# Slice attention in an audio tower: token sums taken transposed in column groups, norm by a second product, keys on GpSimd, sums from a ninth column

## The chip, the cores and the metric

One Trainium2 chip, one of its cores. The metric is device time in microseconds of one launch that does the whole computation; smaller is better.

## The reference

The input is 32 sequences of 750 tokens with 64 features. Half of the tokens are selected (375), and four layers follow, each added to its input: attention with relative positions, a mixture of 8 experts, slice attention (`_L1_attn_ref`), and an attention with 4 heads and 4 query experts (`_L1_ffn_ref`). The change touches slice attention alone. Cut to what matters (B 32, T 375, C 64, H 8 heads, D 8 per head, G 64 slices):

```python
tmp_x = (x_q @ W_in + b_in).reshape(B, T, H, D).transpose(0, 2, 1, 3)
slice_weights = softmax((tmp_x @ W_slice + b_slice) / temperature, axis=-1)   # B H T G
slice_norm = slice_weights.sum(axis=2)                                        # B H G
slice_ = einsum('bhnc,bhng->bhgc', tmp_x, slice_weights)
token = slice_ / (slice_norm[:, :, :, None] + 1e-05)
q, k, v = token @ W_q + b_q, token @ W_k + b_k, token @ W_v + b_v
attn = softmax(q @ k.swapaxes(-2, -1) / sqrt(D), axis=-1)
out = einsum('bhgc,bhng->bhnc', attn @ v, slice_weights)
return out.transpose(0, 2, 1, 3).reshape(B, T, C) @ W_out + b_out
```

`x_q` is the layer norm of the running activations h.

## The kernel before, in words

The kernel has five stages, one after the other: scoring (`score_tokens`), selection and first attention (`select_attend`), experts (`experts`), slices (`slices`) and query experts (`query_experts`). The slices stage shares a block with the start of the last stage: the early steps of query experts run in the last rounds of slices.

In the slices stage a sequence's 375 tokens are three tiles of 125 (`NT`), its 8 heads four pairs (`PS`), and a pair has 128 rows of slices (2 heads of 64). The stage is a software pipeline of 32 sequences plus a fill and a drain. In round r each engine runs a list written out by hand (the `step` functions at L1736, L1851 and L2018): the first part of sequence r, the next of r-1, then r-2, r-3 and r-4. An engine executes its list strictly in order and waits on semaphores; each wait is a count of finished sequences.

The path of one sequence:

- VectorE copies h and takes mean and variance (`norm.start`, L1234 to L1242); GpSimd takes the root (`norm.take_root`, L1248 and L1250); VectorE applies them (`norm.apply`, L1258); TensorE transposes (L1267), ScalarE keeps the result.
- TensorE takes the logits of the slice weights, a tile at a time (`logits`, L1641), and the head tokens (`tokens`, L1648). VectorE takes the maximum per head (`negate_max`, L1922 and L1924), ScalarE the exponentials into `E` (`exps`, L1803).
- VectorE sums the exponentials (`sum_up`, L1929) and inverts the sums (`invert`, L1935), spreads them into `rwide` (`widen`, L1941, three copies) and scales the tokens by them into `tin`, with the inverse sum itself as a ninth column (`divide`, L1952 and L1954).
- TensorE transposes `E` pair by pair (`turn_weights`, L1658) and `rwide` (`turn_sums`, L1720), and takes the sums over tokens (`gather_slices`, L1670): `E` is the stationary operand, 125 tokens by 128 slices, and 18 columns of `tin` are moved, 3 tiles for each of 4 pairs. The result has slices on the partitions; the ninth column of a head is its slice norm.
- VectorE takes from it the normalised tokens (`slice_tokens`, L1962 to L1967) into `tok`; TensorE transposes `tok` (`turn_tokens`, L1680); VectorE copies it to `tokT` and adds its halves to `bothT` (`turned_tokens`, L1976 to L1978), and spreads `bothT` to the block keys (`own_keys`, L1983).
- TensorE takes queries and values (`project`, L1684 and L1685) and the scores of all heads (`scores`, L1691); VectorE takes their maximum and subtracts it (`shift`, L1989 and L1991), ScalarE takes exponentials into `EA`, TensorE transposes them (`turn_attention`, L1697), ScalarE keeps them.
- VectorE sums `EA` and inverts (`attention_sums`, L1997 and L1998). TensorE multiplies by the values (`attend`, L1703), VectorE divides (`attended`, L2007) into `OB`.
- TensorE spreads the result over the tokens (`spread`, L1712): four pairs, each with 32 stationary columns in a column group of its own and 375 moved columns. VectorE multiplies by the transposed inverse sums (`out`, L2017), TensorE projects (`project_out`, L1726), VectorE adds to h (`add`, L2023).

A float32 product shows as two records in the trace, a transpose as one.

The order of a round around the change. TensorE: attend(r-3), turn_weights(r-2, 3), norm transpose(r), turn_tokens(r-2), spread(r-3), turn_weights(r-1, 0), logits, tokens, project(r-2), turn_weights(r-1, 1), logits, scores(r-2), turn_sums(r-1), logits, project_out(r-3), first half of gather_slices(r-1), turn_attention(r-2), turn_weights(r-1, 2), second half of gather_slices(r-1). VectorE: norm.start(r), add(r-4), negate_max(r-1, 0), attention_sums(r-3), norm.apply(r), slice_tokens(r-2), attended(r-3), sum_up(r-1), turned_tokens(r-2), invert(r-1), negate_max(r, 1), own_keys(r-2), widen and divide(r-1), out(r-3), shift(r-2), negate_max(r, 2). GpSimd: take_root(r), and in rounds 1 to 4 one part of the clearing of buffers of the last stage (`q.clear`); after the rounds the first steps of query experts, `leave_rest` and `other_parts` (L2991 to L2996), whose results are moved by DMA.

A transfer of constants (`fconst`) and one of packed weights (`weights`) are issued in the scoring stage. A matrix product with a column group (32 columns) is used elsewhere too: in `weigh_values` of the first attention (L639), four heads with 32 stationary columns and 125 moved columns.

## Time and profile before

| what | value |
| --- | --- |
| time, median of 3 runs (lowest, highest) | 3182.33 us (3175.29, 3184.69) |
| the profiled execution: its time, its span | 3183.66 us, 3181.9 us |
| TensorE matmul busy | 2969.3 us, 93% of the span |
| VectorE busy | 2585.7 us, 81% |
| ScalarE busy | 1806.3 us, 57% |
| GpSimd busy | 1307.3 us, 41% |
| mean granted TensorE clock | 0.953 of full speed |
| slices stage, from its first products to its last | 1517 to 1985 us of the span |

The profile is one execution; the sums of the prediction are made against that execution. Its page divides the span in 40 slices of 80 us; the granted clock is full in nearly all of them but those of the slices stage. The chain that ended last is given by engine: PE 34%, DVE 13%, the rest small, as shares of the span (the chain is not attributed to a line everywhere). In the slices stage it runs mostly over TensorE lines. Times within the trace are counted from the start of the span.

### The profile page before, as it was taken

How to read it: one execution, taken by the hardware profiler on the slowest of the kernel's cores; microseconds unless marked ns; L12 is line 12 of the kernel's file. 1: busy time of each engine (PE TensorE's matmuls, PEld its weight loads, DVE VectorE, ACT ScalarE, POOL GpSimd, SP SyncE). 2: the span in 40 equal slices, each digit the busy share in tenths (PEclk: the TensorE clock that was granted, in tenths of full speed). 3: DMA queues.
4: the chain of work that ended last, by engine and by line, in shares of the span. 5: the costliest groups of instructions: out<-in, count | busy, mean ns of one | idle time of the engine just before them, and what ended most of it. 6: DMA issues, size and time to landing. Idle time of an engine off the chain costs nothing.

```text
span 3181.9 us, 72607 instructions
## 1 busy us (share of the span) xinstructions
PE 2969.3 (93%) x24964; PEld 2136.3 (67%) x24964; DVE 2585.7 (81%) x7699; ACT 1806.3 (57%) x4484; POOL 1307.3 (41%) x1368
## 2 busy tenths in 40 slices
PE   0699999999999979999799999999999999999995
PEld 0488888888888844444577777666666666666663
DVE  4788888888888658887778886688888888888873
ACT  0255555555555535555567775466666666666662
POOL 1435353545454324443100001356555555555542
PEclk9999999999999979999778988899999999999996
DMA  4100000000000000000000001432332233233210
GB/s 149 37 22 17 23 16 23 16 23 16 23 16 16 2 1 1 1 1 1 1 1 2 1 1 19 54 42 41 50 50 42 44 50 46 42 50 50 42 23 4
DMA packets 69714, 84.24 MB, mean 26 GB/s; under 512 B 19592, under 2 KB 64968, under 8 KB 68968
## 3 DMA queue, kind: packets, MB, share of 16 engines
q1 hardware_dynamic: 68328, 79.20, 13.8%
q8 instruction: 205, 3.36, 0.5%
q14 instruction: 157, 1.29, 0.2%
q10 hardware_dynamic: 1024, 0.39, 0.1%
HBM read 29.93 MB, written 3.17 MB: 10 GB/s over the span
## 4 chain that ended last, share of the span: by engine, by line
PE 34%; DVE 13%; POOL 2%; issue 2%; ACT 1%; DMA 0%; SPq 0%; POOLq 0%; DVEq 0%; ACTq 0%
PE psum L2310 4%; PE psum L2296 3%; PE psum L2324 3%; PE psum L2283 3%; PE psum L1641 3%; PE psum L2347 3%; DVE qe_top L2763 3%; PE psum L1670 2%; PE psum L1658 2%; POOL qe_root L3013 2%; DVE qe_y L2741 1%; PE psum L1712 1%; PE psum L1703 1%; PE psum L2259 1%; DVE qe_fo L2741 1%
## 5 line engine op out<-in xcount | busy, mean ns | idle before, releaser
L2763 DVE TENSOR_REDUCE qe_top<-psum 125x1 f32<-125x375 f32 (+2 forms) x896 | 499.4, 596 | 102.5 <-PE psum L2283 101.2
L2570 ACT ACTIVATE qe_E<-psum 125x375 f32<-125x375 f32 (+1 forms) x896 | 454.7, 531 | 210.7 <-PE psum L2283 203.7
L2283 PE MATMUL psum<-bconst 125*125 125x125 bf16 (+2 forms) x1792 | 466.5, 260 | 0.0
L606 PE MATMUL psum<-Q,K 96*125 96x125 f32 (+3 forms) x2304 | 404.4, 311 | 0.5 <-ACT E L817 0.4
L606 PEld LDWEIGHTS psum<-Q,K 96*125 96x125 f32 (+1 forms) x2304 | 334.5, 189 | 24.5 <-issue 1.2
L1156 POOL TENSOR_TENSOR Q<-rot 64x375 f32<-64x375 f32 (+1 forms) x256 | 305.7, 1213 | 71.5 <-DVE rot L957 59.4
L2310 PE MATMUL psum<-qe_Q,qe_K 97*125 97x375 bf16 (+2 forms) x1536 | 316.6, 284 | 5.2 <-DMA qe_Q<-qe_maxT 2.4
L817 ACT ACTIVATE E<-psum 125x500 f32<-125x500 f32 x384 | 226.2, 589 | 165.2 <-PE psum L626 163.9
L2296 PE MATMUL psum<-qe_K,qe_Q 96*125 96x375 bf16 (+2 forms) x1536 | 308.6, 282 | 3.3 <-DVE qe_top L2763 3.1
L812 ACT CAST half_scores<-psum 125x250 bf16<-125x250 f32 x384 | 140.6, 366 | 221.9 <-PE psum L611 194.8
L2283 PEld LDWEIGHTS psum<-bconst 125*125 125x125 bf16 x1792 | 248.6, 139 | 11.4 <-issue 7.7
L2310 PEld LDWEIGHTS psum<-qe_Q,qe_K 97*125 97x125 bf16 x1536 | 168.7, 137 | 125.4 <-issue 74.5
L987 DVE TENSOR_REDUCE mx<-psum 125x1 f32<-125x250 f32 x384 | 159.2, 415 | 95.4 <-PE psum L619 91.5
L2324 PE MATMUL psum<-qe_E,qe_v_aug 125*32 125x375 f32 (+2 forms) x3072 | 235.8, 386 | 0.8 <-ACT qe_E L2570 0.5
L916 DVE SCALAR_TENSOR_TENSOR counted<-s_row,s_loc,bconst 125x750 bf16<-125x750 f32 x192 | 231.3, 1205 | 5.8 <-DMA s_row<-scores 5.3
L2296 PEld LDWEIGHTS psum<-qe_K,qe_Q 96*125 96x125 bf16 x1536 | 171.7, 139 | 88.3 <-DVE qe_top L2763 61.4
L2991 POOL TENSOR_TENSOR qe_rest<-qe_rest,qe_parts 128x375 f32<-128x375 f32 x96 | 93.5, 975 | 305.7 <-ACT qe_rest L2551 280.5
L1164 POOL TENSOR_TENSOR x_left<-x_gated,x_three 125x384 f32<-125x384 f32 x32 | 29.3, 916 | 453.6 <-ACT x_three L768 453.6
L1569 POOL TENSOR_TENSOR x_prob<-fconst,x_shifted 125x24 f32<-125x24 f32 x32 | 133.1, 4161 | 165.8 <-DVE x_shifted L1486 165.8
L1803 ACT ACTIVATE s_E<-psum,s_neg_top 125x64 f32<-125x64 f32 x768 | 168.5, 340 | 6.9 <-DVE s_neg_top L1924 6.2
L1248 POOL TENSOR_TENSOR sn_rstd<-sn_mean_var,fconst 125x3 f32<-125x3 f32 x32 | 6.2, 192 | 401.3 <-DVE sn_mean_var L1242 401.3
L982 DVE TENSOR_TENSOR most<-psum,half_scores 125x250 bf16<-125x250 f32 x384 | 156.9, 409 | 16.7 <-ACT half_scores L812 16.1
(341 smaller groups left out, 7255.1 us busy)
## 6 DMA issues: line engine op xcount, KB each, us to landing
qe_Q<-qe_parts SPq DMA_DIRECT2D x192, 187.5 KB, 4.6
s_row<-scores SPq DMA_DIRECT2D x32, 366.2 KB
qe_K<-qe_parts SPq DMA_DIRECT2D x192, 46.9 KB, 4.5
x_tokens<-x SPq DMA_DIRECT2D x32, 187.5 KB
x_chunks<-x SPq DMA_DIRECT2D x4, 750.0 KB
E<-x SPq DMA_DIRECT2D x4, 750.0 KB
out<-qe_hout SPq DMA_DIRECT2D x32, 93.8 KB
weights<-weights_in SPq DMA_DIRECT2D x1, 2363.5 KB, 24.4
```

The lines of the kernel that those rows point to most:

```text
L606: nc.tensor.matmul(out[:, first * TP:(first + n) * TP].rearrange("p (o q) -> p o q", o=n), t.K[0:rows(h), par, h, jt * TP:(jt + 1) * TP], ...
L817: nc.scalar.activation(t.E[:, slot(par, u)], bank[0:TP, 5 + u % 3, 0:4 * TP], ACT.Exp, scale=scale).then_inc(e_done, 1)
L916: nc.vector.scalar_tensor_tensor(t.counted[:], t.s_row[:, par, :], t.s_loc[:, c:c + 1], B("tie")[:, c, :], ALU.subtract, ALU.is_ge, accum_ ...
L987: nc.vector.tensor_reduce(t.mx[:, u:u + 1], bank[0:TP, 4, 0:2 * TP], AX, ALU.max).then_inc(max_found, 1)
L1156: last = nc.gpsimd.tensor_tensor(t.Qb(par)[at:at + D, h, part, 0:cols], t.rot[at:at + D, p, 2 * part, 0:cols], t.rot[at:at + D, p, 2 * par ...
L1803: last = nc.scalar.activation(E[:, par, it, h * G:(h + 1) * G], bank[0:TP, 2 + it, h * G:(h + 1) * G], ACT.Exp, bias=neg_top[:, it * HS + ...
L2283: return nc.tensor.matmul(out, B("ident_b")[0:TP, 0:TP], rhs, start=False, stop=True, skip_group_check=True)
L2296: nc.tensor.matmul(out[:, i * cols:(i + 1) * cols], Q[0:RS, slot, h * EE + e, it * TP:(it + 1) * TP], K[0:RS, slot, h, 0:cols], start=i == ...
L2310: nc.tensor.matmul(out[:, i * cols:(i + 1) * cols], K[:, slot, h, jt * TP:(jt + 1) * TP], Q[:, slot, h * EE + e, jt * TP:S], start=i == 0, ...
L2324: last = nc.tensor.matmul(bank[32 * h:32 * h + 32, 0, jt * TP:S], v_aug[:, slot, jt, 32 * h:32 * h + 32], E[:, e % 2, a:a + cols], start=j ...
L2570: nc.scalar.activation(E[:, e % 2, a:a + width], bank[0:TP, 4 + n % 2, 0:width], ACT.Exp).then_inc(e_done, 1)
L2763: nc.vector.tensor_reduce(dst, src, AX, ALU.max).then_inc(m_read, 1)
```

## The change

- The stationary and the moved operand of `gather_slices` change places. Now 32 columns of `tin` (two heads of nine, the rest zero) are stationary and `E` is moved, 128 columns; the four pairs go to four column groups, so the result is already transposed: 9 rows for each head, slices in columns 0 to 127 of the bank.
- A second set of products with the same `E` has `rwide`, the spread inverse sums, as its stationary operand: the slice norm then stands at each of a head's rows, in columns 128 to 255. There are 48 records in a round in place of 24. Tiles 0 and 1 are taken in the first place, tile 2 in the second.
- `tok`, `turn_tokens` and `turned_tokens` are gone. `slice_tokens` adds a constant to the norms (1e-5, or 3e38 where the other head's slices stand), takes the reciprocal of 128 by 128, and multiplies, straight into `tokT`.
- `own_keys` goes to GpSimd, after `take_root`, with the sum of the halves.
- `widen` is one copy of 216 elements in place of three of 64, and waits for `sl_ready`; `divide` is one product of 216 elements with `rwide`, and waits for `rwide_ready` in place of `sl_ready`. `t_in` has a ninth column of ones.
- `attention_sums` is gone: the values have a ninth column of ones, so `attend` gives the sums too, and `attended` starts with a reciprocal of them.
- Block constants, `MB`, `keys` and `kq` have 128 rows in place of 72. The constants grow by 185 columns, the weights by 116 (of 128 rows, 4 bytes each).
- At the end of the slices stage `q.take_norm_root(0, 0)` of GpSimd is in round 32, ahead of its `own_keys`; in rounds 1 to 4 `q.clear` comes after `own_keys`.

```diff
@@ tensor
-            def gather_slices(b, par, half):
-                if half == 0:
+            def gather_slices(b, par, tiles):
+                if 0 in tiles:
                     pe.wait_ge(tin_ready, b + 1)
                     pe.wait_ge(rT_kept, b + 1)
-                flat = tin[:].rearrange("p (t h) d -> p t (h d)", t=NT)
-                for p in (2 * half, 2 * half + 1):
-                    for it in range(NT):
-                        last = nc.tensor.matmul(bank[:, 7, p * 2 * DS1:(p + 1) * 2 * DS1],
-                                                E[:, par, it, p * 128:(p + 1) * 128],
-                                                flat[:, it, p * 2 * DS1:(p + 1) * 2 * DS1],
-                                                start=it == 0, stop=it == NT - 1)
-                if half == 1:
+                for it in tiles:
+                    for at, columns in ((0, tin), (128, rwide)):
+                        for p in range(PS):
+                            last = nc.tensor.matmul(bank[32 * p:32 * p + 32, 7, at:at + 128], columns[:, it * PS + p, :],
+                                                    E[:, par, it, p * 128:(p + 1) * 128], start=it == 0 and at == 0, stop=it == NT - 1,
+                                                    skip_group_check=True)
+                if NT - 1 in tiles:
                     last.then_inc(sl_ready, 1)
-
-            def turn_tokens(b):
-                pe.wait_ge(tok_ready, b + 1)
-                wait(pe, OB_ready, b)
-                nc.tensor.transpose(bank[:, 5, 0:128], tok[:], F("ident")).then_inc(tok_turned, 1)
             def project(b):
                 pe.wait_ge(tokT_ready, b + 1)
+                wait(pe, OB_ready, b)
                 nc.tensor.matmul(bank[0:R, 5, 0:128], MB[:], tokT[:], start=True, stop=True)
-                nc.tensor.matmul(bank[:, 5, 128:128 + PS * DS], tokT[:], W("wv_s"), start=True,
+                nc.tensor.matmul(bank[:, 5, 128:128 + PS * DS1], tokT[:], W("wv_s"), start=True,
                                  stop=True).then_inc(kqv_ready, 1)
@@ vector
             def widen(b):
                 own.wait(dve)
                 wait(dve, r_turned, b)
-                for it in range(NT):
-                    last = nc.vector.tensor_copy(
...
-                last.then_inc(rwide_ready, 1)
+                wait(dve, sl_ready, b)
+                nc.vector.tensor_copy(rwide[:, :, 0:2 * DS1].rearrange("p a (h d) -> p a h d", h=2),
+                                      rsum[:].rearrange("p (a h o) -> p a h o", h=2, o=1)
+                                      .to_broadcast((TP, NT * PS, 2, DS1))).then_inc(rwide_ready, 1)
             def divide(b):
                 dve.wait_ge(t_kept, b + 1)
-                wait(dve, sl_ready, b)
-                nc.vector.tensor_tensor(tin[:, :, 0:DS], t_in[:].rearrange("p (a d) -> p a d", d=DS),
-                                        r.to_broadcast((TP, NT * HS, DS)), ALU.mult)
-                nc.vector.tensor_copy(tin[:, :, DS:DS1], r).then_inc(tin_ready, 1)
+                dve.wait_ge(rwide_ready, b + 1)
+                nc.vector.tensor_tensor(tin[:, :, 0:2 * DS1], t_in[:].rearrange("p (a h) d -> p a (h d)", h=2),
+                                        rwide[:, :, 0:2 * DS1], ALU.mult).then_inc(tin_ready, 1)
             def slice_tokens(b):
                 dve.wait_ge(sl_ready, b + 1)
-                wait(dve, tok_turned, b)
...
-                own.link(dve, nc.vector.reciprocal(rnorm[:], rnorm[:]))
...
-                last.then_inc(tok_ready, 1)
-            def turned_tokens(b):
...
                 wait(dve, kqv_ready, b)
                 wait(dve, keys_ready, b)
-                nc.vector.tensor_copy(tokT[:], bank[0:R, 5, 0:128])
-                own.link(dve, nc.vector.tensor_copy(bothT[:], bank[0:R, 5, 0:G]))
-                nc.vector.tensor_tensor(bothT[:], bothT[:], bank[0:R, 5, G:128], ALU.add).then_inc(tokT_ready, 1)
-            def own_keys(b):
...
+                own.link(dve, nc.vector.tensor_tensor(rnorm[:], bank[:, 7, 128:256], F("norm_add"), ALU.add))
+                own.link(dve, nc.vector.reciprocal(rnorm[:], rnorm[:]))
+                nc.vector.scalar_tensor_tensor(tokT[:], bank[:, 7, 0:128], F("one_add"), rnorm[:], ALU.add,
+                                               ALU.mult).then_inc(tokT_ready, 1)
-            def attention_sums(b):
...
             def attended(b):
-                own.wait(dve)
                 dve.wait_ge(o_ready, b + 1)
                 wait(dve, out_ready, b)
-                o = bank[:, 5, 0:PS * DS].rearrange("p (a d) -> p a d", a=PS)
+                o = bank[:, 5, 0:PS * DS1].rearrange("p (a d) -> p a d", a=PS)
+                own.link(dve, nc.vector.reciprocal(sumA[:], o[:, :, DS]))
@@ gpsimd
+            def own_keys(b):
+                pool.wait_ge(tokT_ready, b + 1)
+                wait(pool, s_ready, b)
+                own.link(pool, nc.gpsimd.tensor_tensor(bothT[:], tokT[:, 0:G], tokT[:, G:2 * G], ALU.add))
+                nc.gpsimd.tensor_tensor(keys[:], F("own_pair"),
+                                        bothT[:].rearrange("p (o g) -> p o g", o=1).to_broadcast((R, PS, G)),
+                                        ALU.mult).then_inc(keys_ready, 1)
             def step(r, par):
                 if alive(r, nb):
                     norm.take_root(pool, r)
+                if isinstance(r, int) and r == nb:
+                    q.take_norm_root(0, 0)
+                if alive(r - 2, nb):
+                    own_keys(r - 2)
                 if isinstance(r, int) and 1 <= r < 5:
                     pool.wait_ge(norm.root, r + 1)
+                    wait(pool, keys_ready, r - 1)
                     q.clear(r - 1)
             rounds(pool, step, LAGS, own_x[2], nb)
-            q.take_norm_root(0, 0)
```

## Rows read from the trace of the kernel before

**Rows 1.** The chain that ended last, TensorE pieces of slices: start us, us, what.

```profile
1666.51 0.89 PE psum L1703 x8
...
1668.11 0.30 PE psum L1680
1668.41 0.77 PE psum L1712 x8
1669.18 0.47 PE psum L1658 x3
...
1674.92 1.30 PE psum L1670 x12
...
1677.02 1.25 PE psum L1670 x12
1678.28 0.89 PE psum L1703 x8
...
1950.68 0.90 PE psum L1703 x8
```

**Rows 2.** Busy time by stretch: PE, PEld, DVE, ACT, POOL, then PEclk, DMA, GB/s.

```profile
1666.00:1679.00 13.00, 12.98 (x100) 10.48 (x100) 12.21 (x48) 10.55 (x44) 1.04 (x2) 1.00 0.01 2
1679.00:1683.00 4.00, 4.00 (x21) 2.24 (x21) 3.28 (x9) 1.70 (x6) 0.00 (x0) 0.57 0.01 2
...
1605.00:1633.00 28.00, 27.55 (x116) 20.12 (x115) 15.65 (x53) 10.59 (x40) 1.04 (x2) 0.53 0.00 1
```

**Rows 3.** Timeline of VectorE in one round at full clock: start us, us, instruction.

```profile
1663.90 0.22 DVE L1242 BATCH_NORM_AGGREGATE sn_mean_var<-sn_stats 125x2 f32<-125x6 f32 x2
...
1665.08 0.68 DVE L1997 TENSOR_REDUCE s_sumA<-s_EA 128x4 f32<-128x512 f32 x1
...
1665.91 0.76 DVE L1258 TENSOR_SCALAR sn_xn<-sn_h_loc,sn_mean_var,sn_rstd 125x64 f32<-125x64 f32 x3
1666.58 0.33 DVE L1962 TENSOR_SCALAR s_rnorm<-psum 64x4 f32<-64x4 f32 x2
...
1667.58 0.39 DVE L2007 TENSOR_TENSOR s_OB<-psum,s_sumA 64x32 f32<-64x32 f32 x2
...
1673.17 0.42 DVE L1989 TENSOR_REDUCE s_topA<-psum 128x4 f32<-128x256 f32 x1 [0.22 <-PE psum L1691]
```

**Rows 4.** Timeline of TensorE in the first attention, a product in column groups and what follows.

```profile
703.75 1.07 PE L639 MATMUL psum<-E,v_aug 125*32 125x125 f32 x32
704.74 0.92 PE L582 MATMUL psum<-weights,xT 96*125 96x128 f32 x6
```

**Rows 5.** Groups of VectorE instructions: count | busy us, mean ns | idle before.

```profile
L368 DVE RECIPROCAL gate<-gate 125x192 f32<-125x192 f32 x1 | 1.4, 1353 | 0.0
...
L2772 DVE RECIPROCAL qe_rs<-qe_tok 125x48 f32<-125x48 f32 x32 | 14.5, 454 | 26.5 <-ACT qe_tok L2581 26.5
...
L1998 DVE RECIPROCAL s_sumA<-s_sumA 128x4 f32<-128x4 f32 x19 | 3.4, 178 | 0.7
...
L1991 DVE TENSOR_TENSOR s_shA<-psum,s_topA 128x256 f32<-128x256 f32 x32 | 13.6, 424 | 1.1
```

**Rows 6.** Timeline of VectorE at the first sequence: the wait for GpSimd's root.

```profile
1524.94 0.21 DVE L1242 BATCH_NORM_AGGREGATE sn_mean_var<-sn_stats 125x2 f32<-125x6 f32 x2
1526.46 0.76 DVE L1258 TENSOR_SCALAR sn_xn<-sn_h_loc,sn_mean_var,sn_rstd 125x64 f32<-125x64 f32 x3 [1.31 <-POOL sn_rstd L1250]
```

**Rows 7.** Group of GpSimd products with 192 elements: count | busy, mean ns | idle.

```profile
L3014 POOL TENSOR_TENSOR qe_rooted<-qe_root,qe_gamma 125x192 f32<-125x192 f32 x64 | 32.7, 511 | 5.0
```

**Rows 8.** Timelines of GpSimd and VectorE in round 4, a clearing beside the norm.

```profile
1559.97 3.84 POOL L2978 MEMSET qe_K<- 1x4500 bf16 x1
...
1560.16 3.78 DVE L1258 TENSOR_SCALAR sn_xn<-sn_h_loc,sn_mean_var,sn_rstd 125x64 f32<-125x64 f32 x3
```

**Rows 9.** Timeline of GpSimd at the end of slices, first step of query experts.

```profile
1966.57 0.89 POOL L2991 TENSOR_TENSOR qe_rest<-qe_rest,qe_parts 128x375 f32<-128x375 f32 x1 [17.09 <-ACT qe_rest L2551]
```

**Rows 10.** DMA issues of the page: KB, us from issue to landing.

```profile
weights<-weights_in SPq DMA_DIRECT2D x1, 2363.5 KB, 24.4
```

More of the change, by code:

```diff
@@ L38 @@
 EPS2 = 1e-8
+FAR = 3e38
 BIG = -1e30
@@ L1702, in attend @@
                 for p in range(PS):
-                    last = nc.tensor.matmul(bank[:, 5, p * DS:(p + 1) * DS], EAT[:, p * 128:(p + 1) * 128],
-                                            vals[:, p * DS:(p + 1) * DS], start=True, stop=True)
+                    last = nc.tensor.matmul(bank[:, 5, p * DS1:(p + 1) * DS1], EAT[:, p * 128:(p + 1) * 128],
+                                            vals[:, p * DS1:(p + 1) * DS1], start=True, stop=True)
                 last.then_inc(o_ready, 1)
@@ L1744, in step @@
                     norm.turn(pe, r)
-                if two:
-                    turn_tokens(b2)
                 if three:
@@ L1897, in vector @@
             own.up(nc.vector.memset(OB[:], 0.0))
-            own.up(nc.vector.memset(tok[:], 0.0))
+            own.up(nc.vector.memset(tin[:], 0.0))
+            own.up(nc.vector.memset(t_in[:], 1.0))
             own.up(nc.vector.memset(one_row[:], 0.0))
             own.wait(dve)
-            owned = tok[:, 0:R].rearrange("p (a e) -> p a e", a=PS)
-            for hh in range(2):
-                at = hh * DS1 + DS
-                own.up(nc.vector.memset(owned[hh * G:(hh + 1) * G, :, at:at + 1], 1.0))
-            own.up(nc.vector.memset(rwide[:, :, 127:128], 1.0))
+            for it in range(NT):
+                own.up(nc.vector.memset(rwide[:, it * PS + PS - 1, 31:32], 1.0))
             own.link(dve, nc.vector.tensor_copy(one_row[96:128, :], F("ident")[96:128, 127:128]))
@@ L1960, in slice_tokens @@
-                for hh in range(2):
-                    rows = slice(hh * G, (hh + 1) * G)
-                    last = nc.vector.tensor_scalar(rnorm[rows, :], sl[rows, :, hh * DS1 + DS], 1e-5, None, ALU.add)
-                own.link(dve, last)
-                own.link(dve, nc.vector.reciprocal(rnorm[:], rnorm[:]))
-                for hh in range(2):
-                    rows, cols = slice(hh * G, (hh + 1) * G), slice(hh * DS1, hh * DS1 + DS)
-                    last = nc.vector.tensor_tensor(owned[rows, :, cols], sl[rows, :, cols],
-                                                   rnorm[rows, :].rearrange("p (a o) -> p a o", o=1)
-                                                   .to_broadcast((G, PS, DS)), ALU.mult)
@@ L1992, in shift @@
                                         .to_broadcast((128, PS, G)), ALU.subtract).then_inc(shA_ready, 1)
[L1994 to L1998 removed]
             def attended(b):
[L2001 removed]
                 dve.wait_ge(o_ready, b + 1)
                 wait(dve, out_ready, b)
[L2004 removed]
+                o = bank[:, 5, 0:PS * DS1].rearrange("p (a d) -> p a d", a=PS)
+                own.link(dve, nc.vector.reciprocal(sumA[:], o[:, :, DS]))
                 for hh in range(2):
                     rows = slice(hh * G, (hh + 1) * G)
[L2007 removed]
+                    last = nc.vector.tensor_tensor(OB[rows, :, hh * DS1:hh * DS1 + DS], o[rows, :, 0:DS],
                                                    sumA[rows, :].rearrange("p (a o) -> p a o", o=1)
@@ L2034, in step @@
                     negate_max(b1, 0)
-                if three:
-                    attention_sums(b3)
                 if zero:
@@ L2046, in step @@
                     sum_up(b1, 1 - par)
-                if two:
-                    turned_tokens(b2)
                 if one_:
@@ L2052, in step @@
                     negate_max(r, 1)
-                if two:
-                    own_keys(b2)
                 if after(0):
```

82 lines of the change are left out of this document (40 added, 42 removed).

## The prediction

> **What bounds the kernel now.** I read the page's slices first: the granted clock is full almost everywhere but in the slices stage, so that stage is limited by something of its own. The chain of waits there [rows 1] is TensorE from end to end. Between two starts of attend (L1703) lie 11.77 us in the round shown (1666.51 to 1678.28), and no gap. Over 22 rounds (1666.51 to 1950.68, 284.17 us) the mean is 12.92 us. The difference of 1.15 us is clock: the busy times by stretch [rows 2] show a clock of 1.00 from 1666 to 1679 and 0.57, that is mostly the lower level of 1.2 GHz, in the 4 us after it. What TensorE did just before that fall was the two halves of the gather, 24 records with 18 moved columns each in 2.55 us, and the first of attend, with 8 moved columns in the code [rows 1].
>
> Is TensorE the only bound at full clock? The timeline of VectorE [rows 3] says no. It has hardly a gap either (it waits 0.22 us at L1989), and a loop runs through both engines: slice_tokens 1666.58 to 1667.58 (1.00), attended until 1667.97 (0.39), turn_tokens and the way to spread until 1668.41 (0.44), TensorE from spread through scores until shift starts at 1673.17 (4.76), and VectorE from shift to the next slice_tokens, 5.18, which makes 11.77. Both TensorE's own list and this loop take the whole round, so a gain on TensorE alone is not paid out. That is the main point of this forecast.
>
> **TensorE's own list.** Gone: turn_tokens 0.30 and the old gather 1.30 + 1.25 [rows 1]. In comes a gather of 48 records, each with 32 stationary and 128 moved columns, four column groups side by side. The nearest row is L639, the same form with 125 columns: 32 records in 0.99 us until the next line starts [rows 4]. Tiles 0 and 1 are 32 records (1.01 us at 128 columns), tile 2 is 16 (0.51 and some 0.05 to enter). Leaving column groups costs too: the transposes behind spread take 0.47 us for three [rows 1]; I add 0.1 for each of the two places. That makes 1.7 to 1.8, and the list is 11.77 - 0.30 - 2.55 + 1.75 = 10.7 us.
>
> Bounds of the gather: 1.5 below (the rate of L639 and nothing else); above, 48 records at the 0.106 us of an old one (2.55 / 24), 5.1 us, if the groups did not overlap. I take the low end, since L639 has the very form. The Trainium skill, TensorEngine Tiling (Array Packing), section Performance Considerations, says that each matmul has an overhead of about 60 cycles, and its section Tiling Modes that a change of mode drains the engine; by these 48 records would cost 1.2 us more at 2.4 GHz as an estimate, and nearly nothing would be won by the swap; the trace does not agree for this form, its 32 records take 31 ns each.
>
> **The loop, step by step.**
> - slice_tokens was 1.00 with tiny tiles. Now an addition of 128 by 128 from PSUM, a reciprocal, and a product from PSUM. Additions: between 0.16 (half of the 0.33 for two of four elements, [rows 3]) and 0.42 (256 elements, L1991, [rows 5]); I take 0.29. The reciprocal is the dear one: 454 ns for 48 elements and 1353 for 192 [rows 5], so 6.24 ns for each element, and 954 ns for 128. With links of 0.04, and the next instruction starting 0.07 before the product's end, 0.33 + 0.99 + 0.22 = 1.54, up by 0.54.
> - attended starts with a reciprocal of four elements, 0.18 [rows 5] and a link: up by 0.22, for it waits for attend and can't be done ahead as before.
> - turn_tokens out of the way: down by 0.30.
> - attention_sums with its reciprocal, 1665.08 to 1665.91 [rows 3]: down by 0.83. But it covered the wait for GpSimd's root. The norm can start 1.52 us after its last aggregate starts (1524.94 to 1526.46, [rows 6]); here that is 1663.90 + 1.52 = 1665.42, and VectorE would now be there at 1665.08: 0.34 of waiting comes back.
> - turned_tokens, own_keys, one widen and one divide less: they lie behind sum_up, in the stretch where VectorE ends by waiting for scores; off the loop, worth nothing, and cover for the rest.
>
> New loop: 11.77 + 0.54 + 0.22 - 0.30 - 0.83 + 0.34 = 11.74 us. At full clock the round stays as it is. TensorE has 10.7 us of work in it and waits some 1.0 us ahead of spread, for OB; the late one next is VectorE's reciprocal.
>
> **Own keys on GpSimd.** Two products of 64 and 256 elements; a product of 192 takes 0.51 [rows 7], one of 375 0.89 [rows 9]; as an estimate 0.3 + 0.65 and a link, 1.0 us, at most 1.4 (twice 0.51 for the second). From tokT to scores lie attended (0.61) and nearly the whole 4.76: 4.9 us of cover. Cost nothing. It does not delay the next root, which comes 9 us later. ScalarE's list is unchanged but for four more columns.
>
> **Clock.** The stretch before the fall held 24 records of 18 columns. They are replaced by records of 128 columns. In its place stands a wait of 1.0 us, next to attend. I take that the clock falls in one of seven rounds. A fall costs 4 us times 0.43 = 1.7 us [rows 2], all of it on the loop: 0.25 a round, so 12.0 us a round. Bounds: none (11.74) and one in each round (13.45). Gain: 22 x (12.92 - 12.0) = 20 us. The other ten rounds are fill, drain and a stretch of 28 us at a clock of 0.53 [rows 2]; I take half of the gain for each, 4.5 us (0 to 15).
>
> **Single terms.** In round 4 a memset of GpSimd stands beside norm.apply, which takes 3.78 us in place of 0.76 [rows 8, 3]; now own_keys comes first and the memset falls beside sum_up: 3 us gained (0 to 3). At the hand-over GpSimd's first leave_rest, at 1966.57 [rows 9], comes after own_keys of the last sequence, which needs the last gather: up to 4 us later, some of it hidden by the queue of DMAs behind it; +1.5 (0 to 4). Memsets of tin and t_in, and 154 KB more of constants, which are 1.6 us at the rate of the weights (2363.5 KB in 24.4 us, [rows 10]) if nothing hides them: +1 (0 to 2).
>
> **Sum.** -20 - 4.5 - 3 + 1.5 + 1 = -25. Against the profiled execution (3183.7, of which the span is 3181.9) this is 3158.7; that execution is 1.3 above the median, so I predict 3157 us.
>
> **The rivals.**
> - A, the reciprocal chain is shorter than I make it (or the wait for the root is), so that TensorE's list bounds, with a full clock: 10.9 a round, 2.0 x 22 = 44, half for ten more, 10: 3127 us. For it: the list is 10.7. Against: 6.24 ns an element comes from two rows. 14%.
> - B, the clock falls as often as now: the excess of 1.15 stays, 12.9 a round, and only single terms are left: 3180 us. For it: a wait beside attend leaves the engine as idle as the narrow gather did. 18%.
> - C, the other side: that wait ahead of spread makes the clock fall in every round, 11.74 + 1.7 = 13.45; 22 x 0.53 = 12, and 2.5 for the rest: 3196 us. It decides from two falls in three rounds on ((12.92 - 11.74) / 1.7). For it: the wait stands right beside attend, whose products move nine columns, and the engine is then idle for longer than it was ahead of the fall in [rows 2]. 12%. [...] The fall shown here came with no wait at all [rows 1], so the rows bear it out only in part.
> - D, the column groups do not overlap with 128 columns and alternating stationary tiles: a gather of 5.1, a list of 14.0, 1.1 x 32 = 35: 3217 us. Against: L639 [rows 4]. 3%.
>
> **How the numbers follow.** My case has 53%, A 14%: faster 0.67. B: same 0.18. C and D: slower 0.15. About 0.3%, 9.5 us, is what a measurement of this kernel can tell from no change. The range goes from a little under A to between B and C, 3122 to 3190; my case alone spans 3145 to 3172.
>
> **What the profile would show.** L1670 at 48 records, about 1.0 and 0.6 us at full clock; over 3 us says D. The reciprocal of 128 by 128 at 0.95 us. TensorE idle ahead of L1712, released by s_OB, about 1.0 us a round; none says A. Starts of L1703 11.7 us apart where the clock is 1.00. Stretches at the lower clock in one of seven rounds; in every second round says B, in each says C. norm.apply waiting some 0.3 us for the root. The forecast is wrong if rounds at full clock differ from 11.7 by over 0.4 us, or if the clock goes the other way.

## The result, and the profile after

| | before | after |
| --- | --- | --- |
| median, 20 runs each (lowest, highest) | 3183.59 us (3173.58, 3194.35) | 3171.45 us (3155.48, 3180.75) |
| ratio, 95% interval | | 0.9959 (0.9946 to 0.9971) |
| the profiled execution: time, span | 3183.66, 3181.9 | 3173.8, 3172.0 |
| mean granted clock | 0.953 | 0.957 |

The change makes the kernel faster by 12 us, 0.4%. Forecast were 25 against the median of the three runs shown; 3171 lies within the range of 3122 to 3190, and the sign is right. The size is half. Nearly everything that the forecast says of a round at full clock came out to a tenth of a microsecond or better; what it says of the clock did not.

The page of after, its busy line and the granted clock over 40 slices:

```profile
PE 2932.4 (92%) x25700; PEld 2081.3 (66%) x25700; DVE 2556.8 (81%) x7380; ACT 1798.0 (57%) x4484; POOL 1341.8 (42%) x1432
...
PEclk9899999999999989999898887899999999999996
```

TensorE and VectorE each lost work, 37 and 29 us of it, and the span fell by 9.9. Most of the slices with a low clock are still those of the slices stage.

The timeline of TensorE in two neighbouring rounds of after: start, duration, instruction, and in brackets the idle time ahead and what ended it.

```profile
1713.57 0.42 PE L1682 MATMUL psum<-s_E,s_tin 125*32 125x128 f32 x8
...
1714.58 0.66 PE L1704 MATMUL psum<-fconst,s_EA 128*128 128x128 f32 x4
...
1715.49 0.43 PE L1682 MATMUL psum<-s_E,s_tin 125*32 125x128 f32 x8
1715.73 0.40 PE L1682 MATMUL psum<-s_E,s_rwide 125*32 125x128 f32 x8
1716.09 1.06 PE L1710 MATMUL psum<-s_vals,s_EAT 128*128 128x9 f32 x8
...
1718.81 0.52 PE L1719 MATMUL psum<-s_ET,s_OB 128*32 128x375 f32 x4 [0.97 <-DVE s_OB L1979]
...
1727.29 0.42 PE L1682 MATMUL psum<-s_E,s_tin 125*32 125x128 f32 x8
1727.53 0.40 PE L1682 MATMUL psum<-s_E,s_rwide 125*32 125x128 f32 x8
1727.88 1.06 PE L1710 MATMUL psum<-s_vals,s_EAT 128*128 128x9 f32 x8
...
1730.60 1.44 PE L1719 MATMUL psum<-s_ET,s_OB 128*32 128x375 f32 x8 [0.97 <-DVE s_OB L1979]
```

The gather of tiles 0 and 1 is 32 records in 1.01 us (1713.57 to 1714.58), that of tile 2 is 16 in 0.60 us (1715.49 to 1716.09). From one spread (L1719) to the next are 11.79 us; it was 11.77 in [rows 1]. Ahead of each spread TensorE now waits 0.97 us for `OB`, where it never waited before. The first spread runs at full speed, the second, after the same products and the same wait, at half speed: its eight records take 1.44 us. The busy times by stretch (columns as in [rows 2]) show that this is the clock:

```profile
1718.81:1730.60 11.79, 10.82 (x110) 7.77 (x110) 10.33 (x32) 9.08 (x37) 2.10 (x5) 1.00 0.01 2
1730.50:1734.50 4.00, 3.90 (x16) 1.77 (x17) 2.16 (x4) 0.67 (x2) 0.73 (x1) 0.57 0.00 0
1735.00:1744.00 9.00, 8.06 (x92) 6.11 (x90) 7.73 (x29) 8.49 (x35) 1.43 (x4) 1.00 0.01 2
...
1640.00:1930.00 290.00, 269.59 (x2428) 187.83 (x2425) 228.48 (x684) 200.42 (x793) 46.21 (x88) 0.89 0.01 2
```

A full round has a clock of 1.00; the one after it starts with 4 us at 0.57, mostly the lower level of 1.2 GHz, and takes 13.43 us. The same view of the kernel before gives 0.89 as well:

```profile
1640.00:1930.00 290.00, 289.59 (x1944) 221.14 (x1944) 248.64 (x914) 208.15 (x801) 22.90 (x44) 0.89 0.01 1
```

So TensorE's clock in the steady rounds was not improved at all in this execution. Of the 27 rounds from the spread at 1586.44 on, eleven take 11.79 to 11.80 us, ten 13.4 or so with one stretch like the one above, and five take longer, four of them 16.4 (a longer stretch). The one left, the first, takes 13.46 us at full clock, since VectorE makes copies for the last stage in it (L2696 to L2703). So 15 of 27 rounds hold a low stretch; the mean of all is 13.26 us. By the clock records of the trace, the 14 low stretches between 1638 and 1930 us all start between 0.1 us ahead of a spread's start and 0.7 us behind it, at the end of the wait for `OB` or just after it.

The timeline of VectorE in one round of after:

```profile
1662.51 0.76 DVE L1270 TENSOR_SCALAR sn_xn<-sn_h_loc,sn_mean_var,sn_rstd 125x64 f32<-125x64 f32 x3 [0.26 <-POOL sn_rstd L1262]
1663.19 0.29 DVE L1959 TENSOR_TENSOR s_rnorm<-psum,fconst 128x128 f32<-128x128 f32 x1
1663.51 0.95 DVE L1960 RECIPROCAL s_rnorm<-s_rnorm 128x128 f32<-128x128 f32 x1
1664.50 0.35 DVE L1961 SCALAR_TENSOR_TENSOR s_tokT<-psum,fconst,s_rnorm 128x128 f32<-128x128 f32 x1
1664.77 0.17 DVE L1976 RECIPROCAL s_sumA<-psum 128x4 f32<-128x4 f32 x1
1664.97 0.39 DVE L1979 TENSOR_TENSOR s_OB<-psum,s_sumA 64x32 f32<-64x32 f32 x2
1665.39 1.75 DVE L1933 TENSOR_REDUCE s_sum<-s_E 125x24 f32<-125x1536 f32 x1
```

slice_tokens goes from 1663.19 to 1664.77, which is 1.58 us; the reciprocal of 128 by 128 takes 0.95 of them, as worked out from two other widths in [rows 5]. The norm waits 0.26 us for GpSimd's root.

The timelines of GpSimd and VectorE in round 4, where the clearing of `qe_K` stood beside the norm [rows 8]:

```profile
1561.44 0.32 POOL L2049 TENSOR_TENSOR s_bothT<-s_tokT 128x64 f32<-128x64 f32 x1 [2.51 <-DVE s_tokT L1961]
1561.84 0.73 POOL L2050 TENSOR_TENSOR s_keys<-fconst,s_bothT 128x256 f32<-128x256 f32 x1
1562.69 3.84 POOL L2958 MEMSET qe_K<- 1x4500 bf16 x1
...
1561.91 1.75 DVE L1933 TENSOR_REDUCE s_sum<-s_E 125x24 f32<-125x1536 f32 x1
...
1571.68 0.76 DVE L1270 TENSOR_SCALAR sn_xn<-sn_h_loc,sn_mean_var,sn_rstd 125x64 f32<-125x64 f32 x3 [0.32 <-POOL sn_rstd L1262]
```

The clearing now starts under a sum that it does not slow (1.75 us there as in every round), and no norm takes 3.78 us any more. But the clearing is not free. It meets a copy of VectorE later in the same round (the first line; the second is the same copy in a round without a clearing), which takes 1.70 us for 0.28:

```profile
1564.97 1.70 DVE L1944 COPY s_rwide<-s_rsum 125x216 f32<-125x216 f32 x1
...
1710.06 0.28 DVE L1944 COPY s_rwide<-s_rsum 125x216 f32<-125x216 f32 x1
```

That round takes 12.65 us (spreads at 1561.93 and 1574.58) with a full clock, 0.85 us more than a steady one.

Where the 9.9 us of the span came from, by the starts of the 32 spreads (L1712 before, L1719 after): the first comes 3.8 us sooner (1565.75 to 1561.93); the next two rounds give 1.6, the 27 after them 2.7, the last two take 1.3 more, and from the last spread to the end 3.1 are gained. The 2.7 are not a faster steady round. Before, these 27 held one round of 22.2 us, around the stretch from 1605 to 1633 with a clock of 0.53 [rows 2], and their first three together take 9.3 us more than those of after. The other 24 had a mean of 12.96 us before and 13.24 after, 6.6 us more in all: by this pair of executions the steady rounds are a little slower. Both kernels vary from run to run by as much as is at stake here (21 us before, 25 after).

### The profile page after: what moved, and what is told of

Read it like the earlier page. It is cut to its first block, busy times and chain, and to the rows that moved or that the text cites. A ratio compares the mean times of both kernels' runs of the same rounds, so it can differ in the third digit from the quotient of the medians.

```text
span 3172.0 us, 73765 instructions
## 1 busy us (share of the span) xinstructions
PE 2932.4 (92%) x25700; PEld 2081.3 (66%) x25700; DVE 2556.8 (81%) x7380; ACT 1798.0 (57%) x4484; POOL 1341.8 (42%) x1432
## 4 chain that ended last, share of the span: by engine, by line
PE 29%; DVE 16%; POOL 3%; issue 3%; ACT 1%; DMA 0%; DVEq 0%; POOLq 0%; ACTq 0%
PE psum L2290 4%; PE psum L2276 4%; PE psum L2304 3%; PE psum L2263 3%; PE psum L2327 3%; DVE qe_top L2743 3%; PE psum L1653 3%; POOL qe_root L2993 2%; PE psum L1670 1%; PE psum L2239 1%; PE psum L1719 1%; DVE qe_y L2721 1%; DVE s_rnorm L1960 1%; DVE qe_fo L2721 1%; PE psum L2346 1%
## 5 line engine op out<-in xcount | busy, mean ns | idle before, releaser
L2983 POOL TENSOR_TENSOR qe_cT<-qe_cU,qe_nz 128x375 f32<-128x375 f32 x128 | 125.2, 987 | 96.4 <-ACT qe_cU L2555 93.8
```

## The experiments

The theory was that the mechanism at full clock is as forecast, and that the loss sits in the clock alone: TensorE's wait ahead of spread, beside the short records of attend, lets it fall in more than half of the rounds. Rivals: the loop itself or the keys on GpSimd cost more than thought, or any added work on TensorE keeps the clock up, wherever it stands. "Useless products" are 128 by 128 by 128 in float32 into a part of bank 0 that nobody reads. The kernel before ran beside all of these, at a median of 3183.5 us.

**Filling the wait.** After, with four, two and one useless product (`keep_busy(4)`, `(2)`, `(1)`) just ahead of the norm's transposes in the list of TensorE, that is between attend and spread:

```diff
+            def keep_busy(n):
+                for _ in range(n):
+                    nc.tensor.matmul(bank[:, 0, 376:504], F("ident"), F("ident"), start=True, stop=True)
...
+                    keep_busy(4)
                     norm.turn(pe, r)
```

> The changed kernel with four products of no use (128 by 128, float32, some 0.86 us at full clock) on TensorE ahead of the norm transpose, where it now waits for VectorE. Nothing of the computation is left out. Theory (the wait of 0.98 us ahead of spread makes the clock fall, and a fall costs a round 1.6 to 4.6 us): the wait shrinks to 0.1 to 0.2 us, rounds at full clock stay near 11.8 to 11.9 us, and falls in the steady rounds go from 12 in 22 to 4 at most; 3140 to 3155 us, faster than the changed kernel by some 20. Rival (the clock falls for another reason, the column groups or attend alone): as many falls as before, and the useless work is paid where the clock is low; 3170 to 3185 us.

> The changed kernel with two products of no use ahead of the norm transpose where the first experiment had four. Nothing is left out. Theory (the clock falls only if what TensorE does in that stretch is too little, and there is a tipping point): the wait ahead of spread 0.55 us, rounds at full clock 11.8 us, few falls or none: 3135 to 3150 us. Rival (the falls lessen in proportion to the filling): half of the gain of the four, 3150 to 3158 us.

> The changed kernel with one product of no use ahead of the norm transpose, where two and four brought the falls from more than half of the rounds to none. Nothing is left out. Theory (there is a tipping point, and the changed kernel stands just below it): one product, 0.21 us, removes at least three quarters of the falls; 3135 to 3150 us. Rival (a gradual effect): a quarter of the gain of four products, 3160 to 3167 us.

Measured, each against the kernel before: four, 3135.14 us, ratio 0.9839 (0.9818 to 0.986), a little better than the range of its theory; two, 3138.46, 0.9857 (0.984 to 0.9874); one, 3136.96, 0.9855 (0.9839 to 0.9872). Busy times by stretch of the kernel with four:

```profile
1600.00:1700.00 100.00, 99.23 (x979) 72.88 (x980) 87.42 (x258) 77.10 (x300) 17.62 (x34) 1.00 0.01 2
```

and of the one with one:

```profile
1640.00:1900.00 260.00, 243.61 (x2468) 176.30 (x2467) 227.65 (x683) 200.49 (x796) 46.36 (x88) 1.00 0.01 2
```

The timeline of TensorE in the kernel with one:

```profile
1715.57 1.06 PE L1710 MATMUL psum<-s_vals,s_EAT 128*128 128x9 f32 x8
1716.84 0.39 PE L1741 MATMUL psum<-fconst 128*128 128x128 f32 x2
1717.07 0.49 PE L1279 MATMUL psum<-fconst,sn_xn 125*128 125x125 f32 x3
1718.30 0.84 PE L1719 MATMUL psum<-s_ET,s_OB 128*32 128x375 f32 x8 [0.75 <-DVE s_OB L1984]
```

(The helper's line numbers shift those of VectorE by 5.) The useless product takes 0.23 us (1716.84 to 1717.07), the wait is still 0.75 us, and the low stretches of the steady rounds are gone: the rounds are 11.80 us in each of the three kernels. So a wait of this length does not lower the clock by itself; 0.23 us less work in a wait 0.22 us longer did. That is 34 us below after: more than the 14 by which after missed the forecast of 3157. A round of 11.8 also shows that the loop and not TensorE's list sets the time: four products, nearly 0.9 us, cost nothing.

**The same products elsewhere, and a longer wait.** Four products on the loop, ahead of the first logits; and the reciprocal taken twice.

```diff
             def logits(b, par, it):
...
+                if it == TILES[0]:
+                    for _ in range(4):
+                        nc.tensor.matmul(bank[0:TP, 2 + it, 0:128], F("ident")[:, 0:TP], F("ident"), start=True, stop=True)
```

> The changed kernel with the same four products of no use in another place, ahead of the first logits of a round, where TensorE does not wait and is busy with wide products on both sides. Nothing is left out. Theory (what counts is the stretch around attend and the wait; this place is on the loop): 0.86 us more in each round at full clock, 12.65 us, the wait ahead of spread still 1.0 us, falls about as many: 3190 to 3210 us. Rival (more work on TensorE anywhere keeps the clock up): no falls, mean round near 12.65, which is less than the 13.1 of the changed kernel: 3155 to 3165 us.

```diff
+                own.link(dve, nc.vector.reciprocal(rspare[:], rnorm[:]))
                 own.link(dve, nc.vector.reciprocal(rnorm[:], rnorm[:]))
```

> The changed kernel with the reciprocal of 128 by 128 taken twice, once into a spare tile. Nothing is left out. Theory (the reciprocal lies whole on the loop slice_tokens, attended, spread, scores, shift): rounds at full clock 12.8 us, 1.0 more, TensorE waits 1.9 to 2.0 us ahead of spread, and the clock falls in nearly every round: mean round 14 us or more, 3195 to 3225 us. Rival (TensorE's list or ScalarE's bounds, the wait ahead of spread is slack): under 0.3 us a round, 3170 to 3180 us.

Measured: elsewhere, 3182.63 us, 1.0 (0.999 to 1.001), between theory and rival; taken twice, 3242.91, 1.0186 (1.0163 to 1.0208). The timeline of TensorE in the first:

```profile
1770.13 0.84 PE L1722 MATMUL psum<-s_ET,s_OB 128*32 128x375 f32 x8 [0.97 <-DVE s_OB L1982]
...
1782.80 0.84 PE L1722 MATMUL psum<-s_ET,s_OB 128*32 128x375 f32 x8 [0.97 <-DVE s_OB L1982]
```

its busy times by stretch:

```profile
1640.00:1900.00 260.00, 241.50 (x2293) 178.33 (x2292) 199.60 (x603) 175.90 (x697) 40.80 (x78) 0.93 0.01 2
```

the timeline of the second, with the two reciprocals:

```profile
1845.81 0.84 PE L1720 MATMUL psum<-s_ET,s_OB 128*32 128x375 f32 x8 [1.86 <-DVE s_OB L1981]
...
1858.60 1.48 PE L1720 MATMUL psum<-s_ET,s_OB 128*32 128x375 f32 x8 [1.96 <-DVE s_OB L1981]
```

and its busy times:

```profile
1640.00:1900.00 260.00, 230.20 (x1784) 157.46 (x1783) 183.40 (x519) 148.31 (x588) 33.67 (x64) 0.77 0.01 1
```

Elsewhere the products leave the wait at 0.97, lengthen a full-clock round by 0.88, to 12.67 us, and the clock keeps falling in about half of the rounds. But the rival is true in part. The clock is 0.93 for 0.89, and the kernel is 11 us slower than after where the added loop is 32 x 0.88 = 28 us, so some 17 us, as an estimate, came back from the clock: the long low stretches of after are gone from its steady rounds, the single ones are not. Only inside the wait did the same products remove them all. The second reciprocal lengthens a full-clock round by 1.00, from 11.79 to 12.79, which shows that VectorE's reciprocal is on the loop with its whole length; and the longer wait lowers the clock to 0.77, so that more than half of the steady rounds take 17.1. That is 71 us over after for 32 x 1.0 = 32 us of added loop, more than the 24 to 54 over after that the expectation allowed; the rest, some 39 us, is clock.

**Keys back on VectorE.** own_keys placed behind negate_max(r, 1), with no part of it on GpSimd:

```diff
                     negate_max(r, 1)
+                if two:
+                    own_keys(b2)
...
-                if alive(r - 2, nb):
-                    own_keys(r - 2)
```

> The changed kernel with own_keys on VectorE again, where it was before, behind negate_max of tile 1. Nothing is left out. Theory (it lies off the loop, in front of the wait of 0.72 us for scores): some 0.6 us more work on VectorE, half of it hidden in that wait; but keys are then ready for scores later, which TensorE may wait for: rounds at full clock 11.8 to 12.1 us; 3168 to 3180 us. Rival (VectorE's own list bounds): 0.6 us in each round, 3190 us and more.

Measured: 3172.53 us, 0.9956 (0.9937 to 0.9974), the same as after (12 executions from 3153.51 to 3178.59); nearly all full-clock rounds take 11.78 to 11.79. The forecast's "cost nothing" holds, and the keys are no part of the gain either.

**The kernel before.** Its TensorE has no wait to fill. One and two useless products at the same place (keep_busy(1) and keep_busy(2) ahead of norm.turn), and the ninth column alone:

> The kernel before with one product of no use (128 by 128, 0.21 us) on TensorE at the same place, behind attend. Nothing is left out. Theory (the narrow gather of 18 columns and attend let the clock fall; TensorE's list and the loop through VectorE are both 11.77 at full clock): rounds at full clock 12.0 us, but clearly fewer falls, so that the mean round goes from 12.92 to between 12.0 and 12.4; 3160 to 3175 us, faster although work is added. Rival (the clock does not depend on what the engine moves there): 0.2 to 0.3 us more in each of 32 rounds, 3190 us.

> The kernel before with two products of no use (0.43 us) where the first such experiment had one. Nothing is left out. Theory (the fall follows from the narrow gather and attend; one product of 0.21 us was too little to tip it): rounds at full clock 12.2 us and few falls, mean round 12.2 to 12.6, 3160 to 3175 us. Rival (in the kernel before, filling does not help, because TensorE has no idle time to fill and each product is paid): rounds of 12.2 us at full clock with as many falls as before, 3190 us.

```diff
-    bdv = z(HS * DS1, PS, DS)
+    bdv = z(HS * DS1, PS, DS1)
...
-            def attention_sums(b):
...
+                own.link(dve, nc.vector.reciprocal(sumA[:], o[:, :, DS]))
```

> The kernel before with one part of the change alone: the values have a ninth column, attention_sums is gone, attended starts with the reciprocal. Nothing is left out. Theory (at full clock TensorE's own list takes the whole round of 11.77 us before the change, so a shorter loop through VectorE buys nothing there): rounds at full clock 11.77 to 11.9 us, no fewer falls, 3178 to 3190 us. Rival (this part carries the gain of the changed kernel): rounds of 11.4 us or fewer falls, 3170 us.

Measured: one, 3180.76, 0.9987 (0.9973 to 1.0001); two, 3193.92, 1.004 (1.0022 to 1.0057); the ninth column alone, 3193.24, 1.0042 (1.0028 to 1.0057). Busy times by stretch of the kernel with two:

```profile
1640.00:1900.00 260.00, 260.00 (x1775) 206.18 (x1774) 217.22 (x802) 183.87 (x704) 20.87 (x40) 0.89 0.01 1
```

and of the one with the ninth column:

```profile
1640.00:1900.00 260.00, 256.31 (x1677) 191.55 (x1676) 206.72 (x772) 179.39 (x695) 19.85 (x38) 0.88 0.01 1
```

With products added, the trace shows TensorE busy for all of the 260 us and its clock is still 0.89; two of them cost 10 us, as their rival said, and remove nothing. In the kernel before the falls come without a wait, though at the same place in the round: by the clock records of its trace, the low stretches between 1640 and 1930 us start between 2.5 us ahead of a spread and 0.4 behind its start, where the last gather and attend stand. So something of the change is needed before the remedy works; whether that is the swap of the gather no run shows, since none has it alone. For one product both expectations missed: neither fewer falls nor the full price. The ninth column by itself takes attention_sums (0.83 us) off VectorE and adds a reciprocal of four elements, but only frees TensorE for 3.7 us of 260. Its 24 steady rounds each hold a low stretch, and 20 of them take 13.3 to 13.6 us; the time is 3 us above the range of its theory. So a part of the change that looks like a gain in the list of VectorE is a loss of 0.4% alone.

**Moving the wait.** After, with attended(r-3) ahead of slice_tokens(r-2) in the list of VectorE, so that `OB` does not stand behind the reciprocal:

```diff
+                if three:
+                    attended(b3)
                 if two:
                     slice_tokens(b2)
-                if three:
-                    attended(b3)
```

> The changed kernel with two entries of VectorE's list exchanged: attended (r-3) ahead of slice_tokens (r-2). Nothing is left out. Theory (the 1.54 us of slice_tokens with its reciprocal make spread late, and nothing else is near): OB comes about 0.8 us after attend's end, TensorE waits 0.1 to 0.3 us ahead of spread, its own list of 10.7 to 10.8 us bounds the rounds, which take 10.8 to 11.1 us at full clock, and the clock holds: 3100 to 3120 us. Rival (VectorE's list, 10.5 us of work with its links, or ScalarE's waits bound near 11.8): rounds of 11.5 us and more, 3135 us or more.

Measured: 3133.01 us, 0.9844 (0.9827 to 0.9862), the best of all. Its TensorE by timeline:

```profile
1698.95 1.06 PE L1710 MATMUL psum<-s_vals,s_EAT 128*128 128x9 f32 x8 [0.65 <-ACT s_EAT L1841]
...
1700.71 0.84 PE L1719 MATMUL psum<-s_ET,s_OB 128*32 128x375 f32 x8
...
1712.38 0.84 PE L1719 MATMUL psum<-s_ET,s_OB 128*32 128x375 f32 x8
```

its busy times by stretch:

```profile
1700.00:1800.00 100.00, 93.88 (x922) 66.31 (x921) 87.94 (x262) 76.82 (x307) 17.86 (x34) 1.00 0.01 2
```

and, of its waits (us in total, times, longest), the one that came:

```profile
PEld psum L1710 <- ACT s_EAT L1841: 23.7, 26, 0.9
```

The wait ahead of spread is gone, but a round is 11.67 us (1700.71 to 1712.38), not the 10.8 to 11.1 expected. A wait of 0.65 ahead of attend has come in its place, for ScalarE's copy of `EAT`. The chain there runs sum_up, negate_max 1, the exponentials of tile 1, those of the attention, those of tile 2, keep_attention (0.48 us at 1710.09), attend, and back through attended and slice_tokens to sum_up: another loop, 0.12 shorter than the one it replaced, with the reciprocal of 128 by 128 still on it. It is the rival that the expectation named. The gain of 38 us over after is again mostly the clock, 1.00 with no useless work; 0.12 a round is 4 us of it.

So I moved keep_attention(r-2) ahead of the exponentials of tile 2 in ScalarE's list, on top of this:

```diff
+                if two:
+                    keep_attention(b2)
                 if zero:
                     exps(r, par, 2)
...
-                if two:
-                    keep_attention(b2)
```

> The kernel with attended ahead of slice_tokens, and now on ScalarE too two entries exchanged: keep_attention (r-2) ahead of the exponentials of tile 2 (r). Nothing is left out. Theory (the rounds of 11.66 us there run over sum_up, negate_max 1, the exponentials of tiles 1 and 2 and keep_attention, for which attend waits 0.65 us): keep_attention comes some 0.9 us sooner, attend does not wait, and the round goes to 11.0 to 11.4 us, bound by TensorE's list (10.8) or by sum_up, which needs the exponentials that are now later: 3108 to 3125 us. Rival (the exponentials of tile 2 are then what comes late, for sum_up of the next round): 11.6 us or more, 3130 us and up.

Measured: 3187.59 us, 1.0014 (1.0003 to 1.0026), far off the theory and 55 us above the kernel it is built on. Each steady round takes 13.6 to 13.65 us with a low stretch in every one. Its busy times by stretch:

```profile
1640.00:1900.00 260.00, 238.15 (x2096) 161.64 (x2093) 200.79 (x590) 175.24 (x686) 40.59 (x77) 0.87 0.01 2
```

of its waits (columns as above) the one that came:

```profile
PE psum L1670 <- ACT s_ET L1822: 25.3, 22, 1.2
```

and its TensorE by timeline:

```profile
1731.37 1.06 PE L1710 MATMUL psum<-s_vals,s_EAT 128*128 128x9 f32 x8
...
1734.36 1.48 PE L1719 MATMUL psum<-s_ET,s_OB 128*32 128x375 f32 x8
...
1748.02 1.48 PE L1719 MATMUL psum<-s_ET,s_OB 128*32 128x375 f32 x8
```

The wait ahead of attend is gone; one of 1.2 us stands right behind it (L1670, the transposes of `E`), and every spread of the steady rounds runs at half speed. But the clock is not all. Ahead of the first low stretch this kernel has a round at full clock, and it takes 12.57 us (timeline of TensorE, 1571.11 to 1583.68, the busy times of that stretch, and one line of ScalarE's timeline in it):

```profile
1571.11 0.54 PE L1670 MATMUL psum<-fconst,s_E 125*128 125x125 f32 x3 [1.15 <-ACT s_ET L1822]
...
1583.68 0.54 PE L1670 MATMUL psum<-fconst,s_E 125*128 125x125 f32 x3 [1.15 <-ACT s_ET L1822]
...
1571.00:1583.70 12.70, 10.96 (x111) 7.88 (x111) 10.52 (x32) 9.33 (x39) 3.74 (x8) 1.00 0.01 2
...
1580.67 0.59 ACT L1841 COPY s_EAT<-psum 128x512 f32<-128x512 f32 x1 [1.49 <-PE psum L1704]
```

ScalarE now waits 1.49 us for the transposes of the attention (L1704) with the exponentials of tile 2 behind that wait, and what follows them, the copy of `ET`, holds up TensorE. So the exchange made a loop that is 0.9 us longer than the 11.67 before it; the exponentials of tile 2 come late, as the rival said.

To see whether the clock is the whole of this loss, four useless products went between attend and the transposes of `E`, with the wait for `t_in` that stood behind them moved ahead as well:

```diff
+                if zero:
+                    wait(pe, t_kept, r)
+                    keep_busy(4)
                 if two:
                     turn_weights(b2, par, 3)
                 if zero:
-                    wait(pe, t_kept, r)
                     norm.turn(pe, r)
```

> The kernel with both exchanges (VectorE's and ScalarE's), which fell to 13.65 us a round with a low clock in each of them, and four products of no use between attend and turn_weights, where its TensorE waits for ScalarE. Nothing is left out. Theory (the exchange on ScalarE is no loss by itself, what costs is the clock that falls in the wait beside attend): no low stretch in the steady rounds, 11.2 to 11.7 us a round, 3110 to 3135 us. Rival (the exchange makes a longer loop, through the exponentials of tile 2 and sum_up): clock at full and rounds still of 12.5 us or more, 3155 us or more.

Measured: 3178.3 us (3158.85 to 3184.55), 0.9981 (0.9964 to 0.9998), where the rival expected 3155 us or more. In the profiled execution (3158.85, the fastest of ten) the steady rounds have no low stretch but one near 1597 us, and they take 12.60 us. The products wait for `t_in` first:

```profile
1711.00 1.16 PE L1741 MATMUL psum<-fconst 128*128 128x128 f32 x8 [0.77 <-ACT s_t_in L1823]
```

So the fill held the clock there too in that execution, and the round is as long as the full-clock round of 12.57 us without the fill and without the moved wait. At full clock, then, ScalarE's exchange is a loss of 0.9 us a round. The other nine executions took 3172.78 us and more at mean clocks of 0.962 to 0.967, for 0.971 in the profiled one; no trace shows them, but by those clocks the fill did not hold as well in them.

## Why the prediction was half right

- **The change's own costs, right.** The gather's 48 records: 1.01 us and 0.60, forecast at "about 1.0 and 0.6", 32 to 38 ns a record, so rival D is out. Reciprocal 0.95, root wait 0.26 for 0.34, slice_tokens 1.58 for 1.54.
- **The loop, right.** 11.74 forecast, 11.79 measured; TensorE waits 0.97 for "some 1.0", on `OB`. Rival A, where TensorE's list bounds, did not come (four useless products in that list cost nothing); a second reciprocal that lengthened the round by its whole 1.00 confirms what the bound is.
- **Keys on GpSimd, right.** 0.32 and 0.73 us for 0.3 and 0.65, and nothing on the loop, by putting them back.
- **Single terms, partly right.** The first spread comes 3.8 us sooner, of which about 3.0 is the clearing that no longer stands beside the norm (3.78 - 0.76); 0.85 of it is lost again in the next round, where it slows the copy, which the forecast of a clearing under sum_up did not see. The other terms, constants and the hand-over with +2.5 together, do not show: the first norm product comes no later (1526.07 for 1526.46), GpSimd's first leave_rest starts 16 us ahead of the last spread in both, and after the last spread the span is 3.1 us shorter. No run takes them apart.
- **The clock, wrong.** The step that failed is "I take that the clock falls in one of seven rounds", 0.25 us a round, and with it the -20 and the -4.5 of the sum. Measured are 15 of 27 rounds with a low stretch, and a mean of 13.26 us where 12.0 was forecast, 1.47 above a full-clock round. The argument, that 128 moved columns in place of 18 would keep the clock up and that the wait would matter little, took the two effects as opposite and one as small. The prediction's rival B had the mechanism: "a wait beside attend leaves the engine as idle as the narrow gather did". It happened: the clock over 1640 to 1930 us is 0.89 in both. In its number B was too high by 9 us: 3180 for 3171 (its own terms, -3 + 1.5 + 1, give nearer 3182). The profiled execution shows where it can lie: the steady rounds brought nothing (24 of them are 6.6 us longer), and 9.3 us came from the first three of the 27, where the long low stretch from 1605 to 1633 did not come again. Why it did not is not known. So that the sign came out right in this pair rests on places to which the forecast gave only its -3 and -4.5, and not on the steady rounds, where it put the -20; that part is luck.
- **Rival C, not as stated, but near.** Its price, 1.7 us a fall, is right for the short stretch (13.43 - 11.79 = 1.64), while the long one costs 4.6 (16.39 - 11.79); its condition, a fall in two of three rounds or more, was missed by little: 15 of 27 is 0.56. The runs give the clock for three waits ahead of spread: 0.89 at 0.97 us, 0.77 at 1.9 us (two reciprocals), and 1.00 at 0.75 us with one product more. The Trainium skill, TensorE: Matmul & The Clock Gate, section "HAM oscillation", tells of a kernel that waits 3 to 5 us for a DMA in each tile and is throttled in each of them; no run here has so long a wait in each round.
- **What the forecast could have been.** With the clock held the same change is worth 45 to 48 us (3135 to 3138 against 3183.5). The mechanical forecast was a full-clock round of unchanged length and all of the gain from the clock, so nearly its whole size hung on the one quantity that no row of before could give.

## What to carry to other kernels

When two kernels differ by the clock of one stage, first compare rounds at full clock, and then count the rounds that are not: the two have separate causes. If the tensor engine waits for a few tenths of a microsecond in each round of a loop and its clock falls in some, put one useless product into that wait, or better, reorder the engine that it waits for; here either gave 33 to 38 us, about three times what the change itself brought. The same product put into a kernel without a wait gained next to nothing (3180.76 us for 3183.5). A part of such a change, or an improvement of it that shortens one wait and opens another, can move the clock the other way, so each has to be run.

## What the runs showed of the hardware

- One useless product of 0.23 us in a round of 11.8, inside a wait that stays at 0.75 us, took the clock of the steady rounds from 0.89 to 1.00 and 34 us off the time. The kernel of the change seems to stand close to an edge: its 20 runs scatter over 25 us, where the four with the product scatter over 2.4.
- The engine can be busy by the trace, in which the ends of products are modelled, without a gap and still have a clock of 0.89 (the kernel before with two products more, 260.00 of 260 us). There, two more products in each round did not raise it.
- Low stretches lock to the loop. With ScalarE's order changed each of some 24 rounds held one. By the clock records it began 0.5 us ahead of the spread at 1584.69 and from 1693 on within 0.04 us of the spread's start, and the round settled at 13.65 us. That kernel differs by this one order from one with no low stretch in its steady rounds; the wait that stood ahead of attend stands behind it and is longer (1.2 us for 0.65). Whether place or length decides is not settled by these runs.
- A clearing of 3.84 us on GpSimd slowed a product of VectorE from 0.76 to 3.78 us [rows 8], and a copy of 216 elements from 0.28 to 1.70 us; both then ended within 0.15 us of the clearing's end. A sum of VectorE that lay under its first 1.0 us was not slowed (1.75 us with and without).
